# The gate of z: one scalar_tensor_tensor on VectorE in place of a product and an addition on GpSimd

**Profiler page.** One profiled execution on the slowest core, in us unless ns is written; L12 is line 12 of the kernel. 1 busy time (PEld: TensorE's weight loads), 2 busy tenths in 40 slices (PEclk: granted clock), 3 DMA queues, 4 the chain that ended last, 5 costly groups with the idle time before them and its releaser, 6 DMA issues.

```text
span 6450.8 us, 52614 instructions
## 1 busy us (share of the span) xinstructions
PE 5074.9 (79%) x13698; PEld 1760.2 (27%) x13698; DVE 5205.2 (81%) x5531; ACT 4216.1 (65%) x6801; POOL 3394.1 (53%) x2532
## 2 busy tenths in 40 slices
PE   4678787787787887877877878878778778788788
PEld 1122222222222222222222222222222222222223
DVE  5888888878888888888788888888888888888883
ACT  4666666766666666667666666666666666666664
POOL 3655555555555555555555555455555555555550
PEclk7789888988988988899988889889899988899889
DMA  6866666666666666666666666666666666666661
GB/s 172 236 191 185 186 190 188 197 184 179 194 194 191 192 182 190 191 191 195 187 180 189 193 193 192 180 185 196 193 196 187 184 188 196 190 190 187 189 191 31
DMA packets 365988, 1200.65 MB, mean 186 GB/s; under 512 B 69056, under 2 KB 70112, under 8 KB 365432
## 3 DMA queue, kind: packets, MB, share of 16 engines
q1 hardware_dynamic: 365688, 1197.29, 63.1%
HBM read 1113.13 MB, written 83.89 MB: 186 GB/s over the span
## 4 chain that ended last, share of the span: by engine, by line
PE 35%; DVE 28%; ACT 20%; issue 12%; DMA 3%; POOL 1%; SPq 1%; DVEq 0%; ACTq 0%; POOLq 0%
PE ga L398 24%; DVE pa L811 12%; DVE hy L780 7%; ACT pa L595 5%; PE gd L418 4%; PE py L390 4%; ACT L704 3%; ACT L717 3%; DMA dd<-spill 2%; ACT hc L590 2%; DVE za L828 2%; PE py L387 2%; ACT ge L710 1%; DVE hc L818 1%; DVE tn_s L845 1%
## 5 line engine op out<-in xcount | busy, mean ns | idle before, releaser
L960 POOL TENSOR_TENSOR dd<-dd,bs 128x512 f32<-128x512 f32 x2048 | 2746.2, 1352 | 2007.5 <-DMA dd<-spill 1999.2
L811 DVE TENSOR_TENSOR_SCAN pa<-pa,state,dd 128x512 f32<-128x512 f32 x2048 | 2573.4, 1276 | 359.4 <-ACT pa L595 345.8
L398 PE MATMUL ga<-tn_s,w_s 128*128 128x512 f32 x2048 | 1141.3, 694 | 457.9 <-ACT hc L573 174.1
L595 ACT ACTIVATE pa<-dd,small_s 128x512 f32<-128x512 f32 x2048 | 1338.0, 685 | 75.2 <-DMA dd<-spill 41.3
L780 DVE TENSOR_TENSOR hy<-pa,cs 128x1024 f32<-128x1024 f32 x1024 | 1246.6, 1217 | 171.9 <-PE py L390 154.1
L418 PE MATMUL gd<-hc,w_s 128*128 128x512 f32 x2048 | 1013.2, 630 | 0.0
L585 ACT ACTIVATE state<-pa 128x2 f32<-128x2 f32 x1024 | 173.2, 169 | 931.8 <-DVE hy L780 930.0
L398 PE MATMUL ga<-xs_s,wx_s 128*128 128x512 f32 x1024 | 551.1, 687 | 235.9 <-ACT gl L640 218.9
L390 PE MATMUL py<-hy,red_s 128*32 128x512 f32 x4096 | 622.3, 681 | 126.5 <-DVE hy L780 126.5
L398 PEld LDWEIGHTS ga<-tn_s,w_s 128*128 128x128 f32 x2048 | 402.7, 212 | 1070.3 <-issue 411.8
L418 PEld LDWEIGHTS gd<-hc,w_s 128*128 128x128 f32 x2048 | 394.8, 201 | 621.3 <-issue 621.3
(11 more groups left out here) (131 smaller groups left out, 5870.9 us busy)
## 6 DMA issues: line engine op xcount, KB each, us to landing
dd<-spill SPq DMA_DIRECT2D x2048, 384.0 KB, 4.3
dd<-spill SPq DMA_DIRECT2D x2048, 128.0 KB, 4.8
spill<-v SPq DMA_DIRECT2D x128, 512.0 KB
xn_s<-in_x SPq DMA_DIRECT2D x32, 512.0 KB, 8.1
x_s<-in_x SPq DMA_DIRECT2D x32, 512.0 KB, 6.3
out_y<-fin_s SPq DMA_DIRECT2D x64, 256.0 KB, 5.7
w_s<-in_w SPq DMA_DIRECT2D x2, 2048.0 KB
hy<-in_taps SPq DMA_DIRECT2D x1, 256.0 KB
```

The lines of the kernel that those rows point to most:

```text
L398: ins = mm(bank_[:], w, r, start=(k == 0), stop=(k == len(pieces) - 1))
L595: f(pa[:, u % 4, :], dd[:, u % SLOTS, 0, :], ACT.Exp, scale=col("A", group(u)[2])).then_inc(sem["exp"], 1)
L811: nc.vector.tensor_tensor_scan(pa[:, u % 4, :], pa[:, u % 4, :], dd[:, u % SLOTS, 1, :], state_at(n if i % PER_IMAGE else None), ALU.mult, ...
L960: tt(at, at, bs[:, c % 2, :], ALU.mult).then_inc(sem["bx"], 1)
```

**Timings so far.**

| what | before |
|---|---|
| median of 3 runs (lowest to highest) | 6457.1 us (6455.78 to 6460.35) |
| the profiled execution's own time, its span | 6452.58 us, 6450.8 us |
| VectorE (DVE) busy | 5205.2 us, 81% |
| TensorE (PE) busy | 5074.9 us, 79% |
| ScalarE (ACT) busy | 4216.1 us, 65% |
| GpSimd (POOL) busy | 3394.1 us, 53% |
| chain that ended last, by engine | PE 35%, DVE 28%, ACT 20%, issue 12%, DMA 3%, POOL 1% |

**Reference program.**

```python
def mamba(x, W_in, W_conv, b_conv, W_xproj, W_dt, b_dt, A_log, D_par, W_outp):
    xz = x @ W_in.T
    xc, z = (xz[..., :DI], xz[..., DI:])
    ...
    xc = jax.nn.silu(jnp.transpose(xt + b_conv[None, :, None], (0, 2, 1)))
    x_dbl = xc @ W_xproj.T
    dt = jax.nn.softplus(x_dbl[..., :RK] @ W_dt.T + b_dt)
    ...
    a = jnp.exp(dt[..., None] * A)
    bx = dt[..., None] * Bm[:, :, None, :] * xc[..., None]
    def step(h, inp):
        a_t, b_t, c_t = inp
        h = a_t * h + b_t
        y = jnp.einsum('bdn,bn->bd', h, c_t)
        return (h, y)
    ...
    y = jnp.swapaxes(ys, 0, 1) + xc * D_par
    y = y * jax.nn.silu(z)
    return y @ W_outp.T
```

**Patch.** Two 128x512 instructions of GpSimd at unit 2 of each chunk and the semaphore between them go. One 128x512 scalar_tensor_tensor of VectorE that computes the same value is put at unit 2, behind the subtraction of one that rounds the exponential (`dr`) and ahead of the subtraction `ev - dr`. It waits for the same two events as the product did. There are 128 chunks in all.

```diff
-    yg=_shifted, sp_err=_prep, sp_round=_prep, xc=_prep_in, sp_sum=_prep, dt=_prep,
+    yg=_shifted, zs=_prep, sp_err=_prep, sp_round=_prep, xc=_prep_in, sp_sum=_prep, dt=_prep,
...
-    bx=_ahead, zg=_prep, zs=_prep, dtx=_prep, yn=_pairs, fin=[(0, 1)],
+    bx=_ahead, dtx=_prep, yn=_pairs, fin=[(0, 1)],
...
                                 dve.wait_ge(*after("sp_exp", i, c))
                                 ts(dr, ev, 1.0, 1.0, ALU.add, ALU.subtract).then_inc(sem["sp_round"], 1)
+                                dve.wait_ge(*after("gate", i, (c - 1) % CH, back=1 if c == 0 else 0))
+                                dve.wait_ge(*after("yg", i, (c - 1) % CH))
+                                stt(zs[:, par, :], ge[:, 0, :], 1.0, zc, ALU.add, ALU.mult).then_inc(sem["zs"], 1)
...
                         if on(prep(c), i):
-                            if u == 2:
-                                pool.wait_ge(*after("gate", i, (c - 1) % CH, back=1 if c == 0 else 0))
-                                pool.wait_ge(*after("yg", i, (c - 1) % CH))
-                                tt(zs[:, par, :], zc, ge[:, 0, :], ALU.mult).then_inc(sem["zg"], 1)
-                                pool.wait_ge(*after("zg", i, c))
-                                tt(zs[:, par, :], zs[:, par, :], zc, ALU.add).then_inc(sem["zs"], 1)
                             if u == 4:
```

**Outcome.** Faster: a run takes 1.5% less time than it did.

| what | before | after |
|---|---|---|
| median, us | 6458.7 (6455.8 to 6476.1, 4 runs) | 6363.1 (6356.0 to 6377.2, 4 runs) |
| span of the profiled execution, us | 6450.8 | 6354.2 |
| VectorE busy, us | 5205.2 | 5137.2 |
| GpSimd busy, us | 3394.1 | 3018.8 |
| TensorE at its lower clock, us in all | 1454 | 1342 |

The ratio is 0.9849, with a 95% interval of 0.9824 to 0.9875: faster by 96 us. VectorE got 128 instructions more and is busy for 68 us less.

What follows compares the result with a forecast made beforehand. The prediction took VectorE to bound the kernel at unit 2: 95 us added against 138 us saved gave -43 us, of which some 35 us would arrive, so 6422 us, with a range of 6370 to 6490 us.

Steps and rivals of the forecast that it cites:

- VectorE bounds unit 2: At unit 2 of each chunk, VectorE was said to be busy for 12.97 of 13.00 us, on the chain that ended last.
- GpSimd stretches its instructions there: At lines 828 and 888, VectorE was said to wait for GpSimd inside its own instructions, 72 and 68 us.
- The path named: At unit 2, two products of line 960, queued behind the two z instructions, were said to stretch lines 828 and 888.
- The saving: At lines 828 and 888, some 70% of 140 us of stretching was expected to go, 98 us.
- the neighbours: Stretched instructions beside those two, lines 818 and 874, were expected to give 40 us more.
- The price of the new instruction: One scalar_tensor_tensor added on VectorE at unit 2 for each of 128 chunks, at 743 ns: 95 us.
- the way to a slower time that was named: Line 960's products stretch other VectorE instructions, or the new one is stretched; some 30 of 138 us won, 6510 us; slower: 0.25.
- The net for VectorE: Price less savings on VectorE, 95 - 138 = -43 us.
- the last one: Later in the chunk VectorE's idle time was expected to absorb part of the 43 us, leaving some 35 us.

**Why the prediction had the way right and the size wrong.**

The forecast was 6422 us, with a range of 6370 to 6490; the kernel took 6363, from 6459 before. The main cause of the gain is that GpSimd's product and addition for z are gone from unit 2: while they were there, they and the products of B that they delayed ran under VectorE's own instructions and stretched them. With a product and an addition put back on GpSimd there, on values that nobody reads, the changed kernel went from 6363 to 6538 us. With z's pair left on GpSimd but moved to unit 4 it took 6307 us. Not quite half of the gain, an estimated 46 us, came from TensorE's clock, which in most tiles no longer fell in the middle of chunk 0.

- **That VectorE bounds unit 2, and that GpSimd stretches its instructions there, was right.** The subtraction `ev + 1 - 1` (line 828) went from 970 ns on average to 491, with nearly the same least and most; the one behind it (line 888) from 1210 to 847. The path named was right too: in 135 of the 139 stretched ones of these two lines a product of B (GpSimd's own product for each unit) was under way, and 126 of these ran right behind z's pair. The Trainium skill, in "SBUF — State Buffer", section "Who interferes with whom", says that a VectorE instruction with two SBUF inputs contends with a GpSimd instruction that reads SBUF, and that beside a VectorE instruction in a two-port mode the one that issues second waits for the whole of the first. The trace agrees: the stretched ones are about 1 us longer (405 to 1431 ns at line 828, 676 to 1629 at line 888, least and median), and the 68 longest of line 828 each ended 0.28 to 0.29 us after the GpSimd instruction that was under way. Instructions with an input in PSUM were not touched here: the 2048 scans of before, with one input in PSUM, last from 1255 to 1292 ns, though a GpSimd instruction was under way at the start of 1066 of them.
- **The saving was put at 98 us for these two lines and came to 61.4 + 46.5 = 108.** For the neighbours, an expert's product (line 818) and one of the input's norm (line 874), it was put at 40 us and came to 9.0 + 39.4 = 48. A product of the tail's norm (line 845) gave 21.9 more and was not in the sum at all, though the pair's own product ran under it in chunk 2.
- **The price of the new instruction was put at 95 us and came to 112.6** (880 ns on average; undisturbed it takes 679). It was stretched in 24 of 128 chunks, in one of them to 1.75 us as a load landed just then and GpSimd started: a part of the collisions moved onto it, as the way to a slower time that was named had it, but a small one. Without the instruction the kernel took 6310 us, so its cost in time is some 56 us.
- **The net for VectorE was put at -43 us and came to -68.** That is a term of the right kind, too small by 25.
- **The step that failed was the last one: "Later in the chunk VectorE has idle time, so not all of it arrives", from 43 us down to 35.** More than all arrived: 96 us from 68. In chunks 1 to 3 the step held, 0.83 us of time a tile for 1.53 of VectorE's busy time. In chunk 0 it did not: 2.43 us of time for 0.98. With VectorE's part shorter, TensorE's matmul for z started 1.05 us earlier and the idle time ahead of it was 2.72 us on average in place of 3.72. TensorE's clock, which before fell to 1.2 GHz for 3.4 us behind that idle time in all 29 tiles looked at, stayed at 2.4 GHz in 25 of 29. In the chunk looked at closely, ten matmul instructions behind it took 2.08 us in place of 3.73. That this is a cause and not a companion is shown by the kernel before with three idle matmuls put into that gap: the clock held in 28 of 29 tiles, and chunk 0 was 1.62 us shorter with VectorE as busy as before. The part of chunk 0's gain that VectorE's busy time does not cover, 2.43 - 0.98 = 1.45 us, is of that size; over 32 tiles it makes the 46 us.
- The forecast read the idle time late in chunk 0 as slack. It was VectorE waiting for TensorE, which itself had waited for VectorE, through ScalarE: VectorE's wait ahead of the addition of the expert sum (line 797) fell from 186.7 to 145.3 us.

The length of the idle time alone does not tell whether the clock falls: before, it fell behind all gaps, from 3.24 to 4.53 us; after, it held behind gaps of 2.42 to 3.48 us and fell behind four of 2.13 to 3.88. What decides in these cases isn't settled.

**What to carry to other kernels.**

An instruction whose least duration is a third of its median may be waiting inside its own row, as here, where the idle time before it showed nothing of it. Look at what another engine does at that moment, and at what pushed that work there, and try to move it before changing the engine that does it. Here the move by two units alone was worth 155 us, a move by one unit nothing, and taking the work over on the busy engine 96. When a path gets shorter, look at the granted clock behind each idle time of TensorE on it: here a gap that shrank by 1 us gave another 1.45 back.

**What the runs showed of the hardware that was not expected.**

- The scalar_tensor_tensor with both tensors in SBUF is stretched by GpSimd like the tensor_tensor: in the changed kernel it took 672 ns at least and 1780 at most, 880 on average; with a pair of GpSimd put back beside it 677 at least, 1766 at most and 1456 on average.
- Three matmuls that compute nothing (591 ns an instruction, two to a matmul) made the kernel 29 us faster, as the clock of the matmuls behind them stayed at 2.4 GHz in chunk 0 (1.62 us a tile less there, 0.79 given back in chunk 1).
- With the gate of z on GpSimd at unit 4 the kernel was as fast as with no gate at all, 6307 against 6310 us: 354 us of GpSimd's busy time cost nothing beyond the intervals, which are 0.3% wide either way.
